# A token tower, linear attention and MLP on eight cores: token ids loaded as one row and spread by a product, row numbers by iota, the scaling of the norm shared by two engines, loads recut, a new order of steps

## The chip, the cores and the metric

The kernel runs on the eight cores of one Trainium2 chip. Each core takes 4 of the 32 sequences and shares nothing with the others. The time is that of the slowest core, in device microseconds (us). Engines are called PE (TensorE), DVE (VectorE), ACT (ScalarE), POOL (GpSimd) and SP (SyncE, which issues DMAs here).

## What is computed

32 sequences of 256 token ids go through a two-layer tower of width 128 with 256 output logits; the logits then go through a linear attention (16 heads of 64) and a gated MLP (hidden 768), each as a residual.

```python
x = embed[tokens] + PE                       # ids 0..255, width 128
for i in range(2):
    h = ln(x)*s1 + b1
    q, k, v = h@wq+bq, (h@wk+bk)/4, h@wv+bv  # 8 heads of 16
    k, v = causal_conv(sb, k), causal_conv(sb, v)
    gates = relu(Z @ gk + gb)**2 + EPS       # Z = outer product of v and k
    o = q @ cumsum(gates*Z) / (cumsum(gates) + EPS)
    x = x + (o / max(norm(o), EPS)) @ wo + bo
    x = x + gelu((ln(x)*s2 + b2) @ ff1 + c1) @ ff2 + c2
h = ln(x)*sf + bf; h = h @ out_k + out_b
h = h + linear_attention(layernorm(h))
h = h + (silu(g @ wg.T) * (g @ wu.T)) @ wd.T     # g = layernorm(h)
```

## The kernel before

A core's 4 sequences are two **streams** of 2 sequences, 512 tokens each, kept as four tiles of 128 tokens by 128 features. All work is cut into **steps**, named `(step, stream, layer or index, part)`, in the list `ORDER`. Every engine walks the whole list and issues what it has in each step; so one list sets the order on PE, DVE, ACT, POOL and SP, and each engine works strictly in that order and waits on semaphores. The last numbers of an entry are the PSUM banks. `KEEP_BUSY` names steps ahead of which PE runs so many products whose result is not used (L1622, 128x128, two records each). They are called fillers below.

The steps that the change and the prediction touch:

- `hot` (L541, DVE) compares the ids with the row numbers `number` and makes a one-hot matrix for each half of the vocabulary. The ids come as int32, copied into all 128 partitions by a broadcasting DMA (L497). `number` is a part of the constants `columns`.
- `look` (L853, PE) multiplies the one-hot matrices with the embedding, 16 products a stream. `embed` (L548, DVE) adds the position table.
- `stats` (L598 to L606, DVE), `pow` (L520, POOL) and `xn` (L613, DVE) are the norm; `turn` (L902, PE) transposes it with `ident`, `high` (L775, ACT) and `low` (L622, DVE) split it in two parts for products in fp32r. The final norm's `xn` is consumed the same way.
- `kv_high`/`kv_low` and `q_high`/`q_low` (L764 ACT, L556 DVE) scale and split the weights of `raw_kvq`; `kv_bias`, `q_bias` (L863, L873, PE) and `kv_add`, `q_add` (L574, DVE) fold the norm's offset in; `q_parts` is L581.
- `kv` (PE), `kv_out` (L631, DVE), `conv` (L937 and L942, PE), `gate_mul`, `gated` (L642 to L664, DVE), `qk` (L992, PE), `mask` (L686, DVE), `av` (L1009, PE), `chain` (L696 to L714, DVE), `f1` and `gelu` (L826, ACT), `f2` (L1071, PE).
- `bias` (L528, POOL) adds a bias to `x` once `xn` has been read. `w_high` (ACT), `w_low` (POOL) and `w_int` (DVE) prepare the weights of the second half.

DMAs at the start, in order. On SP: ids of stream 0, `raw_kvq`, ids of stream 1, `taps`, `rows`, `raw_late`, `ff2` twice, then the matrices of the second half. On ACT: `table` (embedding and positions together, 256 KB), `columns` (30 KB), `ident` (64 KB), `masks` (384 KB). The last matrix, `W_oT`, waits on SP until all the weight preparation of the tower has been done.

Of the kernel before, what the change touches and what calls it, by code (L numbers as in the profile page):

```python
# [52 lines left out]
START_UP = ("hot", "look", "kv_high", "kv_low", "kv_bias", "kv_add", "q_high", "q_low", "q_bias", "q_add", "q_parts",  # L53
# [6 lines left out]
    ("hot", 0, 0, 0), ("q_bias", 0, 0, 0, 7), ("q_high", 0, 0, 0), ("q_add", 0, 0, 0), ("q_low", 0, 0, 0),  # L60
    ("hot", 1, 0, 0), ("look", 0, 0, 0, 4), ("look", 1, 0, 0, 3), ("kv_bias", 0, 0, 0, 2), ("embed", 0, 0, 0),
    ("stats", 0, 0, 0), ("kv_high", 0, 0, 0), ("embed", 1, 0, 0), ("pow", 0, 0, 0), ("kv_add", 0, 0, 0),
    ("xn", 0, 0, 0), ("turn", 0, 0, 0, 3), ("stats", 1, 0, 0), ("pow", 1, 0, 0), ("high", 0, 0, 0), ("low", 0, 0, 0),
    ("kv_low", 0, 0, 0), ("q_parts", 0, 0, 0), ("q", 0, 0, 0, 1), ("kv", 0, 0, 0, 7), ("xn", 1, 0, 0),
    ("kv", 0, 0, 1, 5), ("q_out", 0, 0, 0), ("kv_out", 0, 0, 0), ("turn", 1, 0, 0, 3), ("kv_out", 0, 0, 1),
    ("conv", 0, 0, 0, 0, 7), ("conv", 0, 0, 1), ("f1_bias", 0, 0, 0, 1), ("conv_out", 0, 0, 0),
    ("conv_out", 0, 0, 1), ("gate_spread", 0, 0, 0), ("high", 1, 0, 0), ("turn_v", 0, 0, 0, 5), ("vT_out", 0, 0, 0),
    ("low", 1, 0, 0), ("kv", 1, 0, 0, 2), ("kv", 1, 0, 1, 6), ("f1_add", 0, 0, 0), ("gate", 0, 0, 0, 1),
    ("kv_out", 1, 0, 0), ("kv_out", 1, 0, 1), ("qk", 0, 0, 0, 7, 0, 3, 2), ("conv", 1, 0, 0, 6, 5),
# [5 lines left out]
    ("qk", 1, 0, 1, 3, 2, 6, 7), ("f1_high", 0, 0, 0), ("mask", 1, 0, 1), ("norm", 0, 0, 0), ("sum", 0, 0, 0, 1),
    ("bias", 0, 0, 0), ("state", 1, 0, 0, 3), ("head_bias", 0, 0, 0, 5), ("av", 1, 0, 0, 7), ("av", 1, 0, 1),
    ("av", 1, 0, 2), ("chain", 0, 0, 0), ("state_low", 1, 0, 0), ("unit", 0, 0, 0, 6), ("head_add", 0, 0, 0),
    ("av", 1, 0, 3), ("apply", 1, 0, 0), ("unit_out", 0, 0, 0), ("floor", 1, 0, 0), ("wo", 0, 0, 0, 3),
    ("f1_low", 0, 0, 0), ("wo_out", 0, 0, 0), ("stats", 0, 1, 0), ("pow", 0, 1, 0), ("norm", 1, 0, 0),
# [10 lines left out]
    ("kv_out", 0, 1, 1), ("conv", 0, 1, 0, 4, 5), ("bias", 1, 1, 0), ("f2_out", 1, 0, 0), ("stats", 1, 2, 0),  # L90
    ("conv", 0, 1, 1), ("pow", 1, 2, 0), ("xn", 1, 2, 0), ("conv_out", 0, 1, 0), ("q", 0, 1, 0, 0),
    ("conv_out", 0, 1, 1), ("head_high", 0, 0, 0), ("head_low", 0, 0, 0), ("turn_v", 0, 1, 0, 4),
    ("vT_out", 0, 1, 0), ("turn", 1, 2, 0, 5), ("high", 1, 2, 0), ("low", 1, 2, 0), ("gate", 0, 1, 0, 2),
    ("kv", 1, 1, 0, 4), ("kv", 1, 1, 1, 3), ("gate_mul", 0, 1, 0), ("q_out", 0, 1, 0), ("qk", 0, 1, 0, 6, 0, 5, 1),
# [1614 lines left out]
```

## Time and profile before

| | |
|---|---|
| median of 3 runs | 268.73 us (268.54 to 268.91) |
| the profiled execution | 268.59 us |
| span of its slowest core (core 4) | 266.5 us |
| spans of its eight cores | 264.3 to 266.5 us |
| PE busy, DVE, ACT, POOL | 243.8 (91%), 160.0, 85.4, 55.3 us |

Times within the profile count from the first instruction of core 4. The busy time of PE holds the fillers. 2.1 us of the profiled execution's time lie outside the span.

### The profile page before, as it was taken

The page shows a single profiled execution, that of the slowest core. Times are in us where ns is not written, and L with a number is a line of the kernel's source. Part 1 is how long each engine was busy: PE and PEld are TensorE (multiplying, and loading weights), DVE is VectorE, ACT ScalarE, POOL GpSimd, SP SyncE. Part 2 cuts the span into 40 slices and gives each one's busy share as a digit, 9 for nine tenths or more (in the row PEclk, how much of TensorE's full clock was granted, in tenths as well). Part 3 has the DMA queues.
Part 4 walks back from the last instruction along what each step waited for, and adds up shares of the span by engine and source line. Part 5 has one row for each costly group of instructions (what it writes and reads, how often), then busy time and mean ns, then how long its engine had stood idle before and what let it go on. Part 6 is the DMA issues. An engine that isn't in the chain of part 4 may idle for free.

```text
span 266.5 us, 5585 instructions; the slowest of 8 cores (264.3 to 266.5 us)
## 1 busy us (share of the span) xinstructions
PE 243.8 (91%) x2274; PEld 212.0 (80%) x2274; DVE 160.0 (60%) x419; ACT 85.4 (32%) x160; POOL 55.3 (21%) x47
## 2 busy tenths in 40 slices
PE   8399899987999999789888999999999999999992
PEld 8398798776888878678877888898987889989881
DVE  0169369998556689886876557543278332483421
ACT  0302317220731641415033322503234523145250
POOL 3013000004230620021306921010010003053361
PEclk9869999999999999999999999999999999999998
DMA  7999910000000030000000000000000000000112
GB/s 105 318 324 341 334 74 2 0 2 0 2 2 2 10 150 2 0 2 1 0 2 0 0 2 2 2 0 0 2 4 0 2 0 4 0 0 2 39 39 79
DMA packets 3848, 12.37 MB, mean 46 GB/s; under 512 B 496, under 2 KB 1648, under 8 KB 3184
## 3 DMA queue, kind: packets, MB, share of 16 engines
q1 hardware_dynamic: 3248, 11.27, 13.2%
q10 hardware_dynamic: 576, 0.75, 1.1%
q8 instruction: 18, 0.29, 0.5%
q14 instruction: 6, 0.05, 0.1%
HBM read 10.98 MB, written 1.05 MB: 45 GB/s over the span
## 4 chain that ended last, share of the span: by engine, by line
PE 69%; DVE 19%; DMA 4%; issue 3%; POOL 2%; POOLq 1%; ACT 0%; DVEq 0%; ACTq 0%
PE ps L1566 8%; PE ps L1460 8%; PE ps L1461 7%; PE ps L1462 7%; DVE att L686 5%; DMA columns<-in_columns 4%; PE ps L1581 4%; PE ps L1071 3%; PE ps L1511 3%; PE ps L1527 3%; PE ps L853 3%; PE ps L831 2%; PE ps L937 2%; PE ps L832 2%; PE ps L833 2%
## 5 line engine op out<-in xcount | busy, mean ns | idle before, releaser
L520 POOL TENSOR_TENSOR rstd<-var,minus_half 128x4 f32<-128x4 f32 x10 | 10.2, 1018 | 103.9 <-DVE var L606 103.8
L1622 PE MATMUL ps<-ones 128*128 128x128 f32 x172 | 24.4, 292 | 3.2 <-DVE m L696 1.7
L1622 PEld LDWEIGHTS ps<-ones 128*128 128x128 f32 x172 | 22.4, 205 | 4.7 <-issue 3.4
L1283 POOL TENSOR_TENSOR hids_low<-hid,hids_high 128x512 fp32r<-128x512 f32 x12 | 15.5, 1300 | 37.2 <-ACT hids_high L1449 37.2
L686 DVE TENSOR_TENSOR att<-ps,masks 128x512 f32<-128x512 f32 x32 | 19.8, 681 | 2.3 <-PE ps L992 2.3
L1071 PE MATMUL ps<-w_f,wide 128*128 128x128 f32 x128 | 16.4, 278 | 0.4 <-issue 0.3
L1071 PEld LDWEIGHTS ps<-w_f,wide 128*128 128x128 f32 x128 | 15.3, 192 | 1.9 <-issue 1.1
L1364 DVE TENSOR_TENSOR hid<-silu,ps 128x512 f32<-128x512 f32 x12 | 8.1, 686 | 11.1 <-PE ps L1566 5.2
L613 DVE TENSOR_SCALAR xn<-x,mv,rstd 128x128 f32<-128x128 f32 x40 | 12.3, 369 | 4.1 <-POOL rstd L520 3.9
L826 ACT ACTIVATE wide<-ps,columns 128x512 f32<-128x512 f32 x16 | 10.6, 688 | 10.6 <-PE ps L833 10.5
L1264 POOL TENSOR_TENSOR brstd<-bvar,minus_half 128x4 f32<-128x4 f32 x4 | 4.0, 1009 | 47.8 <-DVE bvar L1302 47.8
L1460 PE MATMUL ps<-wv_high,gram_high 128*128 128x512 f32 x32 | 13.1, 411 | 0.0
L1581 PE MATMUL ps<-wd,hids_high 128*128 128x256 f32 x48 | 12.0, 286 | 0.9 <-POOL hids_low L1283 0.9
L1462 PE MATMUL ps<-wv_high,gram_low 128*128 128x512 f32 x32 | 12.6, 394 | 0.0
L1461 PE MATMUL ps<-wv_low,gram_high 128*128 128x512 f32 x32 | 12.6, 394 | 0.0
L528 POOL TENSOR_TENSOR x<-x,rows 128x512 f32<-128x512 f32 x8 | 11.2, 1398 | 5.2 <-DVE xn L613 5.2
L1581 PE MATMUL ps<-wd,hids_low 128*128 128x256 f32 x48 | 11.8, 282 | 0.0
L775 ACT ACTIVATE xT0h<-ps 128x512 fp32r<-128x512 f32 x5 | 3.0, 597 | 27.4 <-PE ps L902 27.4
L1442 ACT ACTIVATE silu<-ps 128x512 f32<-128x512 f32 x12 | 7.2, 599 | 11.8 <-PE ps L1566 6.0
L1581 PEld LDWEIGHTS ps<-wd,hids_high 128*128 128x128 f32 x48 | 9.1, 190 | 1.6 <-POOL hids_low L1283 1.3
L1449 ACT ACTIVATE hids_high<-hid 128x512 fp32r<-128x512 f32 x12 | 7.5, 633 | 7.2 <-PE ps L1581 7.2
L992 PE MATMUL ps<-wide,vT 32*128 32x256 f32 x128 | 9.4, 400 | 0.3 <-DVE m L696 0.3
(262 smaller groups left out, 657.4 us busy)
## 6 DMA issues: line engine op xcount, KB each, us to landing
taps<-in_taps SPq DMA_DIRECT2D x1, 1024.0 KB, 13.4
raw_wv<-in_W_vT SPq DMA_DIRECT2D x1, 1024.0 KB, 17.2
raw_wq<-in_W_q SPq DMA_DIRECT2D x1, 1024.0 KB, 20.7
wk<-in_W_kT SPq DMA_DIRECT2D x1, 1024.0 KB, 24.2
wo<-in_W_oT SPq DMA_DIRECT2D x1, 1024.0 KB, 5.9
out<-bxn SPq DMA_DIRECT2D x4, 256.0 KB, 2.4
...
```

Of the source, the lines that this page charges most:

```text
L528: pool.tensor_tensor(x[s][:], x[s][:], bias.unsqueeze(1).to_broadcast([P, J, D]), ALU.add).then_inc(x_step[s], 1)
L613: ins = dve.tensor_scalar(xn[s][:, j, :], x[s][:, j, :], mv[s][:, j, 0:1], rstd[s][:, j:j + 1], ALU.subtract, ALU.mult)
L686: dve.tensor_tensor(masked[:, :, PAIR * g:PAIR * g + PAIR, :], bank("qk", s, l, j, g)[:].rearrange("p (n r t) -> p n r t", n=2, r=PAIR), c ...
L826: act.activation(gl[s][:, j, :], bank("f1", s, l, j)[:], ACT.Gelu_apprx_tanh, bias=b_f1[:, l, j:j + 1]).then_inc(gl_made[s], 1)
L1071: ins = pe.matmul(out[:, D * j:D * j + D], gl[s][:, f, P * j:P * j + P], w_f2[l][:, f, :], start=(f == 0 and j == 0), stop=(f == FC - 1), ...
L1283: pool.tensor_tensor(hids[1][:, halves, :], hid[:, half, :], hids[0][:, halves, :].bitcast(F32), ALU.subtract).then_inc(hid_low[s], 1)
L1460: pe.matmul(out, lhsT[0], rhs[0], start=start, stop=False, **kw)
L1461: pe.matmul(out, lhsT[0], rhs[1], start=False, stop=False, **kw)
L1462: return pe.matmul(out, lhsT[1], rhs[0], start=False, stop=stop, **kw)
L1566: ins = pe.matmul(out[:], w[:, k, P * b:P * b + P], x[:, k, :], start=(k == half == 0), stop=(k == KC - 1 and half == 1))
L1581: ins = pe.matmul(out, hids[half][:, halves, P * j:P * j + P], wd[:, b, :], start=(b == half == 0 and j % 2 == 0), stop=(b == HC - 1 and h ...
L1622: pe.matmul(bank(*name)[:, 0:P], ones[:], ones[:], start=True, stop=True)
```

## The change

1. **Ids.** All 1024 ids of a core come by one DMA of 4 KB into one partition. DVE turns them to fp32r (step `ids`), a product on PE with a row of ones spreads them over the partitions into a PSUM bank (step `spread`), and `hot` reads that bank. The row numbers are made by an `iota` on POOL, so `hot` waits for no constants.
2. **Loads.** `table` is cut in `embed` and `pos` (128 KB each); `ident` is a part of `columns` (now 94 KB), which moves from ACT's queue to SP's, second behind the ids.
3. **Norm.** In the tower, `xn` of tiles 0 and 1 stays on DVE; tiles 2 and 3 are done by ACT as `rstd * x + shift`, where DVE first makes `shift = -mean * rstd` (128x2). `turn` waits for each half. `bias` on POOL waits for both. The norms of the second half (`b_xn`) are as before.
4. **Fillers** multiply zeros in place of ones; 62 calls in place of 86.
5. **Order.** `ORDER` is new throughout.

```diff
-    ident = spare_room.take("ident", [P, P])
+    number = sb("number", [P, VC])
+    zeros = spare_room.take("zeros", [P, P])
+    one_row = sb("one_row", [1, P], F32R)
-    def load_ids(eng, s):
-        eng.dma_start(ids[s][:], a["token_ids"][s].unsqueeze(0).to_broadcast([P, TOK])).then_inc(ids_in[s], 16)
...
-        load_ids(sp, 0)
+        sp.dma_start(ids[:], a["token_ids"].unsqueeze(0)).then_inc(ids_in, 16)
+        sp.dma_start(columns[:], a["columns"]).then_inc(columns_in, 16)
...
+        pool.iota(number[:], [[P, VC]], base=0, channel_multiplier=1, allow_small_or_imprecise_dtypes=True)\
+           .then_inc(pool_begun, 1)
...
+            dve.tensor_copy(ids_row[s][:], ids[:, s, :]).then_inc(prep, 1)
...
-                dve.tensor_scalar(hot[s][:, v, :], ids[s][:], number[:, v:v + 1], None, ALU.is_equal)\
+                dve.tensor_scalar(hot[s][:, v, :], bank("ids", s)[:], number[:, v:v + 1], None, ALU.is_equal)\
...
-            for j in range(J):
+            dve.scalar_tensor_tensor(out=shift[s][:], in0=mv[s][:, J // 2:J, 0], scalar=-1.0,
+                                     in1=rstd[s][:, J // 2:J], op0=ALU.mult, op1=ALU.mult).then_inc(xn_made[s], 1)
+            for j in range(J // 2):
...
-        act.dma_start(table[:], a["table"]).then_inc(table_in, 16)
-        act.dma_start(columns[:], a["columns"]).then_inc(columns_in, 16)
-        act.dma_start(ident[:], a["ident"]).then_inc(table_in, 16)
+        act.dma_start(embed[:].rearrange("p v d -> p (v d)"), a["embed"]).then_inc(embed_in, 16)
+        act.dma_start(pos[:].rearrange("p c d -> p (c d)"), a["pos"]).then_inc(pos_in, 16)
...
+        elif step == "xn":
+
+            act.wait_ge(xn_made[s], 2 * l + 1)
+            for j in range(J // 2, J):
+                ins = act.activation(xn[s][:, j, :], x[s][:, j, :], ACT.Identity,
+                                     bias=shift[s][:, j - J // 2:j - J // 2 + 1], scale=rstd[s][:, j:j + 1])
+            ins.then_inc(ln_act[s], 1)
...
+            pe.matmul(claim(pe, "ids", s)[:], one_row[:], ids_row[s][:], start=True, stop=True).then_inc(pe_begun, 1)
```

What the list does is seen in rows of the order. **DVE at the start**, before; `hot` is L541, `x` L548, `w_q` and `w_kv` are weights:

```order
1 L532 MEMSET ones 128x128
2 L541 TENSOR_SCALAR hot_128<-ids_126,columns 128x512 x2
3 L574 TENSOR_TENSOR columns<-columns,ps 128x2
4 L556 SCALAR_TENSOR_TENSOR w_q0l<-raw_kvq,columns,w_q0h 128x128
5 L556 SCALAR_TENSOR_TENSOR w_q1l<-raw_kvq,columns,w_q1h 128x128
6 L541 TENSOR_SCALAR hot_129<-ids_127,columns 128x512 x2
7 L548 TENSOR_TENSOR x_77<-ps,table 128x512
```

and after, to the norm of stream 0:

```order
3 L549 CAST one_row<-ones 1x128
4 L555 CAST ids_row_132<-ids 1x512
5 L555 CAST ids_row_133<-ids 1x512
6 L563 TENSOR_SCALAR hot_134<-ps,number 128x512 x2
7 L563 TENSOR_SCALAR hot_135<-ps,number 128x512 x2
8 L570 TENSOR_TENSOR x_79<-ps,pos 128x512
9 L620 BN_STATS stats_83<-x_79 128x6 x4
10 L625 BN_AGGR mv_85<-stats_83 128x2 x4
11 L628 TENSOR_SCALAR var_87<-mv_85 128x4
12 L578 SCALAR_TENSOR_TENSOR w_kv0l<-raw_kvq,columns,w_kv0h 128x256
```

The q weights have left the start; w_kv, which stood behind the norm's split, stands between the statistics and `xn`.

**PE at the start**, before and after (`ones` or `zeros` are fillers, `columns,raw_kvq` the q bias, `raw_kvq,columns` the kv bias):

```order
1 L1622 MATMUL ps<-ones 128x128 x18
2 L873 MATMUL ps<-columns,raw_kvq 128x1 x2
3 L853 MATMUL ps<-table,hot_128 128x128 x8
4 L853 MATMUL ps<-table,hot_129 128x128 x8
5 L863 MATMUL ps<-raw_kvq,columns 128x256 x2
6 L1622 MATMUL ps<-ones 128x128 x7
7 L902 MATMUL ps<-ident,xn_79 128x128 x4
8 L1622 MATMUL ps<-ones 128x128 x7
```

```order
1 L1657 MATMUL ps<-zeros 128x128 x4
2 L879 MATMUL ps<-ids_row_132,one_row 128x512
3 L1657 MATMUL ps<-zeros 128x128
4 L879 MATMUL ps<-ids_row_133,one_row 128x512
5 L888 MATMUL ps<-embed,hot_134 128x128 x8
6 L888 MATMUL ps<-embed,hot_135 128x128 x8
7 L1657 MATMUL ps<-zeros 128x128
8 L908 MATMUL ps<-columns,raw_kvq 128x1 x2
9 L937 MATMUL ps<-columns,xn_81 128x128 x4
```

No bias product stands ahead of `look` any more, and 32 filler calls ahead of the first kv product have become 8.

**ACT around the first gelu**, before and after (`wide` from `columns` is gelu, `xTh` the split):

```order
37 L826 ACTIVATE wide_117<-ps,columns 128x512 x4
38 L775 ACTIVATE xT1h<-ps 128x512
39 L826 ACTIVATE wide_118<-ps,columns 128x512 x3
```

```order
41 L856 ACTIVATE wide_121<-ps,columns 128x512 x2
42 L798 ACTIVATE xn_82<-x_80,shift_92,rstd_90 128x128 x2
43 L856 ACTIVATE wide_121<-ps,columns 128x512 x2
44 L805 ACTIVATE xT1h<-ps 128x512
45 L856 ACTIVATE wide_122<-ps,columns 128x512 x3
```

ACT's part of the norm of stream 1 now stands between two gelus of stream 0.

## Rows read from the trace of the kernel before

**Rows 1.** The page: engines, and the granted clock of PE in 40 slices

```profile
PE 243.8 (91%) x2274; PEld 212.0 (80%) x2274; DVE 160.0 (60%) x419; ACT 85.4 (32%) x160; POOL 55.3 (21%) x47
PEclk9869999999999999999999999999999999999998
```

**Rows 2.** Busy time by stretch, columns as named; last row the fillers alone

```profile
core 4: us, PE busy (x) PEld busy (x) DVE busy (x) ACT busy (x) POOL busy (x), PEclk, DMA share, GB/s
59.00:147.00 88.00, 78.39 (x743) 67.55 (x744) 65.15 (x201) 30.00 (x53) 22.39 (x18) 1.00 0.04 13
147.00:262.00 115.00, 114.06 (x1002) 98.83 (x1002) 56.61 (x117) 40.14 (x74) 27.38 (x20) 1.00 0.02 6
...
59.00:147.00 88.00, 13.42 (x98) 12.11 (x98) 1.00 0.04 13
```

**Rows 3.** The chain of waits: start us, us, what

```profile
1.14 10.09 DMA columns<-in_columns
...
12.18 6.69 PE ps L853 x32
...
28.25 2.02 PE ps L937 x16
...
59.11 0.88 DVE stats L598 x4
```

**Rows 4.** DMA issues, us to landing last; the ids' two; bytes moved early

```profile
out<-bxn SPq DMA_DIRECT2D x4, 256.0 KB, 2.4
raw_kvq<-in_raw_kvq SPq DMA_DIRECT2D x1, 384.0 KB, 9.9
masks<-in_masks ACTq DMA_DIRECT2D x1, 384.0 KB, 13.5
table<-in_table ACTq DMA_DIRECT2D x1, 256.0 KB, 7.3
...
DMA to landing us min/median/max: 7.4/8.8/10.2
...
0.00:8.00 8.00, 5.91 (x36) 5.75 (x36) 0.17 (x1) 0.00 (x0) 2.06 (x7) 1.00 0.73 128
```

**Rows 5.** The timeline of the start: start us, us, engine, line, operation

```profile
11.25 0.88 DVE L541 TENSOR_SCALAR hot<-ids,columns 128x512 f32<-128x512 int32 x2 [10.27 <-DMA columns<-in_columns]
...
16.01 0.69 DVE L548 TENSOR_TENSOR x<-ps,table 128x512 f32<-128x512 f32 x1 [1.45 <-PE ps L853]
16.74 0.87 DVE L598 BATCH_NORM_STATS2 stats<-x 128x6 f32<-128x128 f32 x4
...
18.49 1.02 POOL L520 TENSOR_TENSOR rstd<-var,minus_half 128x4 f32<-128x4 f32 x1 [15.89 <-DVE var L606]
...
20.45 1.11 DVE L613 TENSOR_SCALAR xn<-x,mv,rstd 128x128 f32<-128x128 f32 x4
...
22.09 0.60 ACT L775 ACTIVATE xT0h<-ps 128x512 fp32r<-128x512 f32 x1 [8.17 <-PE ps L902]
```

**Rows 6.** PE in two stretches of 2 us; PEclk is the granted clock

```profile
15.00:17.00 2.00, 2.00 (x12) 2.00 (x11) 0.95 (x3) 0.00 (x0) 0.00 (x0) 0.50 0.92 305
21.00:23.00 2.00, 2.00 (x20) 1.99 (x19) 1.82 (x13) 0.60 (x1) 0.00 (x0) 1.00 0.95 323
```

**Rows 7.** The timeline of DVE from the first mask

```profile
37.24 2.48 DVE L686 TENSOR_TENSOR att<-ps,masks 128x512 f32<-128x512 f32 x4 [1.19 <-PE ps L992]
39.64 0.68 DVE L642 TENSOR_TENSOR sq<-ps,kc 128x512 f32<-128x512 f32 x1
...
41.65 0.76 DVE L664 SCALAR_TENSOR_TENSOR gk<-gate,kc 128x256 f32<-128x256 f32 x2
...
56.96 0.75 DVE L556 SCALAR_TENSOR_TENSOR w_f10l<-raw_late,columns,w_f10h 128x512 fp32r<-128x512 f32 x1
```

**Rows 8.** The timeline of POOL and of DVE at 79 us

```profile
78.83 1.28 POOL L528 TENSOR_TENSOR x<-x,rows 128x512 f32<-128x512 f32 x1
...
78.90 2.06 DVE L613 TENSOR_SCALAR xn<-x,mv,rstd 128x128 f32<-128x128 f32 x4 [1.12 <-POOL rstd L520]
```

More of the change, by code:

```diff
@@ L59 @@
 ORDER = [
[L60 to L69, printed above, removed]
@@ L75 @@
[L75 to L79, printed above, removed]
@@ L90 @@
[L90 to L94, printed above, removed]
@@ new lines @@
+    ("kv_high", 0, 0, 0), ("hot", 1, 0, 0), ("look", 0, 0, 0, 2), ("embed", 0, 0, 0), ("look", 1, 0, 0, 3),
+    ("stats", 0, 0, 0), ("kv_low", 0, 0, 0), ("pow", 0, 0, 0), ("embed", 1, 0, 0), ("xn", 0, 0, 0),
+    ("q_bias", 0, 0, 0, 4), ("turn", 0, 0, 0, 5), ("kv_bias", 0, 0, 0, 6), ("high", 0, 0, 0), ("stats", 1, 0, 0),
+    ("low", 0, 0, 0), ("kv", 0, 0, 0, 7), ("kv", 0, 0, 1, 0), ("kv_add", 0, 0, 0), ("pow", 1, 0, 0), ("xn", 1, 0, 0),
+    ("turn", 1, 0, 0, 1), ("kv_out", 0, 0, 0), ("kv_out", 0, 0, 1), ("q_high", 0, 0, 0), ("q_low", 0, 0, 0),
@@ new lines @@
+    ("conv", 0, 0, 0, 2, 3), ("conv", 0, 0, 1), ("high", 1, 0, 0), ("conv_out", 0, 0, 0), ("conv_out", 0, 0, 1),
+    ("low", 1, 0, 0), ("kv", 1, 0, 0, 5), ("q_add", 0, 0, 0), ("q_parts", 0, 0, 0), ("kv", 1, 0, 1, 6),
+    ("bias", 1, 0, 0), ("turn_v", 0, 0, 0, 7), ("q", 0, 0, 0, 0), ("q", 1, 0, 0, 1), ("vT_out", 0, 0, 0),
+    ("gate_spread", 0, 0, 0), ("q_out", 0, 0, 0), ("gate", 0, 0, 0, 4), ("kv_out", 1, 0, 0), ("kv_out", 1, 0, 1),
+    ("conv", 1, 0, 0, 2, 3), ("gate_mul", 0, 0, 0), ("gated", 0, 0, 0), ("qk", 0, 0, 0, 5, 6, 7, 0),
@@ L376, in token_tower @@
     gk_heads = [t[:].rearrange("p j (q r) (u e) -> p (j q) (r u) e", r=PAIR, e=HD)[:, :, ::PAIR + 1, :] for t in gk]
-    table_in, columns_in, masks_in, raw_in, taps_in, rows_in, f2_in = [sem(n + "_in") for n in (
-        "table", "columns", "masks", "raw", "taps", "rows", "f2")]
-    begun, zeroed, w_bias, w_high = sem("begun"), sem("zeroed"), sem("w_bias"), sem("w_high")
-    prep = sem("prep")
+    ids_in, embed_in, pos_in, columns_in, masks_in, raw_in, taps_in, rows_in, f2_in = [sem(n + "_in") for n in (
+        "ids", "embed", "pos", "columns", "masks", "raw", "taps", "rows", "f2")]
+    prep, pool_begun, pe_begun, w_high = [sem(n) for n in ("prep", "pool_begun", "pe_begun", "w_high")]
     passed = sem("passed")
@@ L426, in claims @@
         out = []
-        if step in bias_at:
-            out.append(("bank", ("bias", step), prep, prep_at[step.replace("bias", "add")]))
+        if step in ("kv_bias", "q_bias", "f1_bias", "head_bias"):
+            out.append(("bank", ("bias", step), prep, prep_at[step.replace("bias", "add"), 0]))
+        elif step == "spread":
+            out.append(("bank", ("ids", s), prep, prep_at["hot", s] + VC - 1))
         elif step == "look":
@@ L1615, in keep_busy @@
         def keep_busy(pe, step, s, b, n):
-            begun, ones = tower.filler
-            pe.wait_ge(begun, 1)
+            prep, zeros = tower.filler
+            pe.wait_ge(prep, 1)
             name = (tower.claims if step in of_tower else claims)(step, s, b, n)[0][1]
@@ L1621, in keep_busy @@
             for _ in range(KEEP_BUSY[step, s, b, n]):
[L1622 removed]
+                pe.matmul(bank(*name)[:, 0:P], zeros[:], zeros[:], start=True, stop=True)
         @block.tensor
```

345 lines of the change are left out of this document (184 added, 161 removed).

## The prediction

> **What bounds the kernel now.** I read the page first: PE is busy 91% of the span, at its full clock in all slices but two early ones [rows 1]. Then the busy times by stretch. From 147 to 262 us PE is busy for 114.06 of 115 us, almost none of it fillers: nothing but less PE work shortens that. From 59 to 147 us it is busy for 78.39 of 88, of which 13.42 are fillers, so 9.6 us idle and 13.4 filled, 23.0 us in which PE has nothing useful to do [rows 2]. Then the chain of waits, for the start: until 11.25 us nothing happens but the wait for `columns`, which `hot` needs for its row numbers; `look` runs to 18.87 us and the first convolution starts at 28.25 [rows 3]. `look` takes 6.69 us for 32 records, 0.21 each [rows 3], and the clock row says why: 0.50 of 2.4 GHz, so 1.2 GHz, after PE had had nothing since its fillers (5.91 us of the first 8 [rows 4]), and full again by 21 us [rows 6]. Last the timeline of DVE from 37.24 us, the first mask: it is a closed row of work until the statistics at 59.11 [rows 3, 7]. So a time won before 37 us is carried through whole, if DVE and PE then find the same work.
>
> **The ids.** The new `hot` waits for a 4 KB load, a cast, a product and the iota. The nearest landing on empty queues is 2.4 us (256 KB out); the ids of before, first on SP too, took 7.4 to 10.2 us, as 128 copied rows [rows 4]. The new load is the first on its queue and small, so I take 2.4: it lands at 3.1 us (bounds 3.1 and 8.1). POOL's iota is not in the trace; its nearest rows are the 1.02 us of the power [rows 5] and the 2.06 us of all POOL work before 8 us [rows 4], so it is done by 3 us, under the ids' load. Cast: 0.5 us, from the 0.88 for two `hot` [rows 5]. Spread, 512 columns: about 0.4 us at the low clock, twice the 0.21 of a `look` record. The first half of `hot` now reads PSUM: between the 0.44 us of before and the 0.69 of an addition that reads PSUM [rows 5]; I take 0.69. That gives 4.9 us. It is a row that speaks against the change: by 0.44 it would be 4.65, and `look` gains nothing, since it waits for the embedding. The Trainium skill (VectorE: DVE Perf Modes, Why PSUM operands drop a tier) has a rule that speaks against this change: a DVE operation loses its faster fp32 mode when an operand lies in PSUM; by that rule too the value is the higher of the two.
>
> **The embedding.** It is first on ACT's queue, half as big as `table`, which landed after 7.3 us [rows 4]. In the first 8 us 128 GB/s moved [rows 4], so embedding, ids and `columns` (226 KB) are 1.8 us of traffic on top of 2.4: 5.0 to 5.3 us. I take 5.3 (bounds 3.1 and 8.0). `look` then starts at 5.3 where it started at 12.18. The Trainium skill (DMA: Bandwidth & Descriptors, Anatomy of one DMA) gives a fixed cost near 2.0 us and little more for a load of this size; by it the estimate for the landing would be 3.0 us, `look` would start behind `hot` at 4.9, and 0.4 us more would be gained. Whether the trace agrees is open: 2.4 us for the late transfers does, 7.3 for the early ones does not.
>
> **The start, step by step.** 16 records of `look` at 1.2 GHz are 3.4 us: 8.7 for stream 0, 12.1 for stream 1. x: 9.5. Statistics to the variance 1.6 us (16.74 to 18.49 less a gap): 11.1; the power 1.0: 12.3 [rows 5]. Meanwhile DVE does w_kv (1.0) and x of stream 1 (0.7, behind `look` at 12.1): 12.9. w_kv hangs on `raw_kvq`: it landed after 9.9 us at 11.1; now 0.5 MB less lies ahead and beside it, and 1.0 MB had moved by 8 us [rows 4], so 8.2, plus 2.2 for a table load and two activations: in time. If it still lands at 11.1, everything after slips by 2.1 us, since w_kv stands ahead of `xn` on DVE. `shift` and two tiles on DVE, two on ACT: 0.9 us for the 1.11 of four on DVE [rows 5]: 13.8. Transposes 0.6, split high 0.6 [rows 5], statistics of stream 1 in between on DVE, split low: 15.9. kv products 1.7 and kv_out 1.4: the first convolution starts at 19.0 in place of 28.25, **9.3 us earlier**. `masks` landed 13.5 us after an issue at 2.1 [rows 4], at 15.6, and is wanted at 15.9; `taps` landed as early and is wanted at 19.0.
>
> **Behind the convolution.** Before, q and its weights were done by then; now the two q products (1.5 us) lie behind it, but the gate, not q, is what DVE waits for there. Convolution 3.1, kv of stream 1 1.4, transpose 0.6, q 1.5, gate 1.1: the gate product ends at 26.7. Before, DVE did mask, then gate work, ending at 42.4 [rows 7]; after, gate work first (39.64 to 42.41, 2.8 us) to 29.5, mask 2.5 us more from 29.8: 32.3. **10.1 us earlier.** The rest to the statistics is the same work, f1's weights included, 16.9 us where it was 16.7: 49.2 for 59.11, **9.9 us earlier**. The q weights and q_parts (2.3 us on DVE) hide under the convolution, where DVE waits; were that cover gone they would cost 2.3.
>
> **From there on.** head_bias (0.7 us of PE) is moved to behind this point: +0.7. The second half has the same products. The slack of 23.0 us is the open quantity: the list is new, and rows cannot tell how it closes; fillers behind this point are about as many as before (54 calls for 50). I take no change, with -4 and +4 as bounds. Ten norms hand half their `xn` to ACT. Each saves 0.2 us on its path at most, and on a few only is PE waiting. One counts more: at 78.90 us four tiles took 2.06 us in place of 1.11, beside a POOL addition of 1.28 us [rows 5, 8]; half of that exposure goes. Together -0.5 (bounds +1.0, if ACT comes late, and -2.0). `W_oT` now waits on SP for head_add, which stands behind the head products; it is 5.9 us of load wanted some 25 us later, and only the sends are queued behind it: nothing. The iota and the zeros as fillers: nothing.
>
> **Sum.** 268.6 (profiled execution) - 9.9 + 0.7 - 0.5 = **258.9 us**. The median of the runs was 0.1 above the profiled execution: 259.0.
>
> **Rivals.**
> - *The loads are late as before.* The first load of ACT's queue took 7.3 us, whatever was asked for, and `raw_kvq` lands at 11.1. `look` would start at 8.1, 2.8 later, x of stream 1 ends at 15.7, the first convolution at 21.8. 268.6 - 7.1 + 0.2 = 261.7. For it: both first loads took over 7 us. Against: both were broken in 128 rows of 2 KB.
> - *The new list closes the slack.* A fifth of the 23.0 us, 4.6, goes: 254.4. For it: `xn` is cheaper on DVE. Against: as many fillers remain.
> - *The new list opens slack,* by 4: 263.
> - *Slower than before: ACT as the new bound.* ACT works in order. `xn` of stream 1 stands between two gelus of stream 0; those then wait for statistics, power and `xn`, and f2 on PE for them. One such wait is at most the 2.8 us from 16.74 to 19.51 [rows 5]; ten norms have it. Fillers are issued all the same, so only the 9.6 us of idle time [rows 2] would take such waits up: from the seventh full wait on, (9.7 + 9.6) / 2.8, the gain is eaten. Eight of them give 268.6 - 9.7 + 22.4 - 9.6 = 271.7. Against: ACT is busy for 85 of 266 us [rows 1], and most of these gelus have their own late input.
> - *Nothing is gained:* the convolution's start was not what the end hung on. 268.6. Against: the closed chain of rows 7.
>
> **Chances.** Forecast 0.60 (256.5 to 261), late loads 0.15, closed slack 0.09, opened slack 0.11, slower 0.04, nothing 0.01. The range 255.0 to 263.5 leaves out the last two and the ends of the slack cases. About 0.2%, 0.5 us, is what a measurement of this kernel tells from no change. Faster 0.95, same 0.01, slower 0.04.
>
> **What would show it.** Right: `look` starts at 5 to 6 us, at 1.2 GHz; the first convolution at 18 to 20 us; the first statistics of layer step 1 at 48 to 51; from 147 us on, shifted by 10, PE as full as before. Wrong: a wait of DVE for `raw_kvq`'s weights ahead of `xn`, or of ACT for `shift` between gelus; PE idle and filler time between the first statistics and the second half's first product away from 23 us; a half clock past 19 us, which would cost up to 2 us in kv and convolution.

## The result

| | before | after |
|---|---|---|
| median of 4 runs each | 268.63 us (268.36 to 268.91) | 271.72 us (271.24 to 272.47) |
| profiled execution | 268.59 us | 271.43 us |
| spans of its eight cores | 264.3 to 266.5 us | 265.9 to 269.6 us |

The ratio is 1.0117, with an interval of 1.0089 to 1.0145: the kernel is 1.2% slower, where 259.0 us and 0.96 were predicted. The page of after, core 6, against [rows 1]:

```profile
span 269.6 us, 5511 instructions; the slowest of 8 cores (265.9 to 269.6 us)
...
PE 246.7 (91%) x2228; PEld 215.5 (80%) x2228; DVE 162.2 (60%) x413; ACT 94.6 (35%) x180; POOL 54.4 (20%) x48
## 2 busy tenths in 40 slices
...
PEclk9999995589999999977977999999999999999998
```

PE has 46 instructions fewer and is busy 2.9 us longer, and the clock row has what before did not: two slices at 0.5, which are 40 to 54 us, one at 0.8 behind them, and four at 0.7 between 115 and 148 us. The times of the start came as forecast. DVE and PE of after, core 6, start us, us, engine, line, operation:

```profile
4.16 2.78 DVE L563 TENSOR_SCALAR hot<-ps,number 128x512 f32<-128x512 f32 x4 [0.70 <-PE ps L879]
9.16 0.69 DVE L570 TENSOR_TENSOR x<-ps,pos 128x512 f32<-128x512 f32 x1 [2.23 <-PE ps L888]
```
```profile
5.42 5.43 PE L888 MATMUL ps<-embed,hot 128*128 128x128 f32 x32
...
18.56 2.02 PE L972 MATMUL ps<-wide,taps 128*128 128x128 f32 x16 [0.53 <-issue]
```

`hot` from PSUM takes 0.69 us each (2.78 for the four), `look` starts at 5.42 and the first convolution at 18.56 us (28.25 in [rows 3], 19.0 forecast). The loss is behind 33 us. By stretch, core 6 of after, columns as in [rows 2]; the row behind the dots is of the fillers alone:

```profile
56.00:147.00 91.00, 80.19 (x725) 70.47 (x725) 62.24 (x189) 34.55 (x65) 20.98 (x16) 0.92 0.04 13
147.00:262.00 115.00, 115.00 (x1024) 100.03 (x1022) 57.42 (x121) 42.06 (x77) 22.74 (x19) 1.00 0.02 6
...
56.00:147.00 91.00, 15.92 (x104) 14.85 (x104) 0.92 0.04 13
```

From 147 us PE is full, as before; in front of it 10.8 us are idle and 15.9 filled, 26.7 for 23.0 before, and part of the useful work runs at half clock.

Spans differ by core, so the runs are compared by means over the cores of the profiled execution. In some runs pairs of cores had a lower clock in the whole program (some 279 us in place of 262); those cores are left out of the means (six are left in e1, e3, e4 and e17, four in e13, e15 and e16), and for these runs no ratio is given. From one execution of a kernel to the next such a mean varies by a standard deviation of 0.1 to 1.0 us (267.8 to 269.0 in the four of after), so a difference below about 1 us says little. Two marks cut the program in three: the first power of layer step 1 (`rstd` number three on POOL, 1.7 us behind its statistics) and the first power of the second half (`brstd`). All in us:

| run | first mark | between | behind | span | time, ratio to before |
|---|---|---|---|---|---|
| before | 60.0 | 80.1 | 125.5 | 265.6 | 268.6 |
| after | 56.6 | 87.5 | 123.6 | 267.8 | 271.7, 1.0117 [1.0089, 1.0145] |
| e1_low_later | 50.7 | 90.0 | 123.6 | 264.3 | |
| e2_fill_gap | 55.4 | 87.8 | 123.9 | 267.1 | 1.0121 [1.0078, 1.0165] |
| e3_xn_on_dve | 56.9 | 87.1 | 123.8 | 267.7 | |
| e4_old_list | 60.6 | 87.0 | 125.5 | 273.0 | |
| e5_lows_apart | 51.2 | 84.9 | 126.1 | 262.2 | 266.1, 0.9872 [0.9828, 0.9916] |
| e6_lows_fill | 50.6 | 83.3 | 126.3 | 260.2 | 265.3, 0.9843 [0.9792, 0.9894] |
| e7_bias_early | 50.4 | 81.2 | 126.0 | 257.6 | 261.7, 0.973 [0.9661, 0.9799] |
| e8_new_start | 53.6 | 86.6 | 125.5 | 265.6 | 269.1, 1.0006 [0.9988, 1.0023] |
| e9_start_no_split | 54.1 | 79.9 | 125.7 | 259.7 | 262.9, 0.978 [0.9764, 0.9796] |
| e10_more_fill | 51.0 | 81.0 | 126.3 | 258.4 | 261.5, 0.973 [0.9713, 0.9748] |
| e11_best_no_split | 51.8 | 81.9 | 126.4 | 260.2 | 263.8, 0.9817 [0.9795, 0.984] |
| e12_one_operand | 54.7 | 87.7 | 123.7 | 266.1 | 270.9, 1.006 [1.0032, 1.0088] |
| e13_first_low | 50.0 | 87.2 | 123.7 | 260.9 | |
| e14_second_low | 56.6 | 85.0 | 125.5 | 267.2 | 270.9, 1.0077 [1.0061, 1.0094] |
| e15_biases_only | 53.7 | 85.0 | 123.6 | 262.4 | |
| e16_old_list_biases | 54.5 | 79.7 | 125.6 | 259.9 | |
| e17_low_and_biases | 50.0 | 84.8 | 123.9 | 258.7 | |

The time is that of the slowest core: the mean span grew by 2.2 us, the time by 3.1.

So after is ahead by 3.4 us at the first mark, where 9.9 were forecast, loses 7.4 between the marks, and gets 1.9 back behind them. The first loss, in core 6, POOL, DVE and PE:

```profile
35.74 2.35 POOL L1305 TENSOR_TENSOR wv_low<-raw_wv,wv_high 128x1024 fp32r<-128x1024 f32 x1 [16.92 <-ACT wv_high L1491]
38.04 1.27 POOL L542 TENSOR_TENSOR x<-x,rows 128x512 f32<-128x512 f32 x1
```
```profile
35.58 0.24 DVE L678 TENSOR_SCALAR gate<-gate,columns 128x32 f32<-128x32 f32 x1
35.86 2.27 DVE L680 TENSOR_TENSOR gate<-gate 128x32 f32<-128x32 f32 x1
38.17 1.76 DVE L687 SCALAR_TENSOR_TENSOR gk<-gate,kc 128x256 f32<-128x256 f32 x2
```
```profile
40.19 1.19 PE L1007 MATMUL ps<-gk,vc 128*128 128x128 f32 x4 [2.71 <-DVE gk L687]
```
```profile
37.00:44.00 7.00, 4.29 (x28) 4.09 (x31) 5.48 (x8) 2.30 (x4) 2.31 (x2) 0.68 0.01 2
44.00:52.00 8.00, 8.00 (x72) 6.73 (x68) 5.99 (x19) 0.44 (x2) 0.00 (x0) 0.50 0.00 0
```

A multiplication of 32 elements per partition takes 2.27 us, until POOL's subtraction (the list's `w_low`) ends; two `gk` take 1.76 for 0.76 beside POOL's addition (`bias`). PE stands for 2.71 us, and what follows runs at 1.2 GHz.

### The profile page after: what moved, and what is told of

Same layout as the page of the kernel before. It is cut to its first block, busy times and chain, and to the rows that moved or that the text cites. A ratio compares the mean times of both kernels' runs of the same rounds, so it can differ in the third digit from the quotient of the medians.

```text
span 269.6 us, 5511 instructions; the slowest of 8 cores (265.9 to 269.6 us)
## 1 busy us (share of the span) xinstructions
PE 246.7 (91%) x2228; PEld 215.5 (80%) x2228; DVE 162.2 (60%) x413; ACT 94.6 (35%) x180; POOL 54.4 (20%) x48
## 3 DMA queue, kind: packets, MB, share of 16 engines
q1 hardware_dynamic: 3106, 10.85, 12.7%
## 4 chain that ended last, share of the span: by engine, by line
PE 70%; DVE 15%; issue 9%; POOL 3%; POOLq 1%; ACT 0%; DVEq 0%; ACTq 0%
PE ps L1601 8%; PE ps L1495 7%; PE ps L1496 7%; PE ps L1497 7%; DVE att L709 5%; PE ps L1616 4%; PE ps L1657 3%; PE ps L1106 3%; PE ps L1546 3%; PE ps L1562 3%; PE ps L861 3%; POOL rstd L533 3%; PE ps L862 2%; PE ps L863 2%; PE ps L1027 2%
## 5 line engine op out<-in xcount | busy, mean ns | idle before, releaser
L533 POOL TENSOR_TENSOR rstd<-var,minus_half 128x4 f32<-128x4 f32 x10 | 11.0, 1098 | 90.2 <-DVE var L628 90.2
L1657 PE MATMUL ps<-zeros 128*128 128x128 f32 x124 | 20.5, 314 | 1.3 <-DVE ones L547 1.3
L1657 PEld LDWEIGHTS ps<-zeros 128*128 128x128 f32 x124 | 18.6, 224 | 2.2 <-DVE ones L547 1.2
L798 ACT ACTIVATE xn<-x,shift,rstd 128x128 f32<-128x128 f32 x20 | 8.8, 486 | 23.7 <-DVE shift L634 23.7
L937 PE MATMUL ps<-columns,xn 128*128 128x128 f32 x40 | 7.5, 303 | 9.4 <-DVE xn L637 9.4
L856 ACT ACTIVATE wide<-ps,columns 128x512 f32<-128x512 f32 x16 | 10.8, 685 | 14.5 <-PE ps L863 14.4
L1399 DVE TENSOR_TENSOR hid<-silu,ps 128x512 f32<-128x512 f32 x12 | 8.2, 684 | 12.1 <-PE ps L1601 7.7
L937 PEld LDWEIGHTS ps<-columns,xn 128*128 128x128 f32 x40 | 4.4, 147 | 11.6 <-issue 10.4
L1370 DVE COPY t<-ps 128x512 f32<-128x512 f32 x8 | 5.4, 690 | 13.6 <-PE ps L1497 11.6
L1616 PE MATMUL ps<-wd,hids_high 128*128 128x256 f32 x48 | 12.1, 287 | 1.0 <-POOL hids_low L1318 1.0
L1044 PE MATMUL ps<-att,gk 128*32 128x128 f32 x256 | 10.1, 311 | 1.6 <-DVE att L709 1.6
L542 POOL TENSOR_TENSOR x<-x,rows 128x512 f32<-128x512 f32 x8 | 10.1, 1265 | 3.8 <-ACT xn L798 3.8
```

The costliest lines, as they stand in the source:

```text
L533: pool.tensor_tensor(rstd[s][:], var[s][:], minus_half[:], ALU.pow)\
L856: act.activation(gl[s][:, j, :], bank("f1", s, l, j)[:], ACT.Gelu_apprx_tanh, bias=b_f1[:, l, j:j + 1]).then_inc(gl_made[s], 1)
L937: ins = pe.transpose(out[:, P * j:P * j + P], xn[s][:, j, :], ident)
L1616: ins = pe.matmul(out, hids[half][:, halves, P * j:P * j + P], wd[:, b, :], start=(b == half == 0 and j % 2 == 0), stop=(b == HC - 1 and h ...
L1657: pe.matmul(bank(*name)[:, 0:P], zeros[:], zeros[:], start=True, stop=True)
```

## The experiments

The theory (A): an operation of DVE that has all its operands in SBUF stands still while POOL runs an operation on SBUF; the new list puts such operations of POOL beside such operations of DVE that PE waits for; and the clock then lengthens the loss. The rival (B): the new list has the slack itself, from its order. (A) is put too widely, as the last sections show: some operations with all operands in SBUF are not stopped.

**First: one subtraction later, the gap filled, the split undone, the old list.** In e1 `w_low` 0 is moved:

```diff
-    ("av", 0, 0, 3), ("w_low", 0, 0, 0), ("qk", 1, 0, 0, 4, 2, 1, 5),
+    ("av", 0, 0, 3), ("qk", 1, 0, 0, 4, 2, 1, 5),
...
-    ("bias", 0, 1, 0),
+    ("bias", 0, 1, 0), ("w_low", 0, 0, 0),
```

> One entry of the list moved: POOL's subtraction for the first half of W_v (2.35 us) goes from beside stream 0's and 1's gate work at 36 us to behind the bias of layer step 1 at 69 us. Theory A (POOL's long operation stretches DVE's gate multiplication from 0.19 to 2.27 us and gk from 0.76 to 1.76; PE then stands still for 2.7 us and its clock falls to half for the work behind): the 2.71 us wait at the state product goes, PE's clock stays full from 37 to 56 us, the first statistics of layer step 1 come at 49.5 to 51 in place of 56.50, and the time falls by 3 to 6 us to 265.5 to 268.5; the second cold stretch at 110 us may stay. Rival B (the new list itself has the slack, POOL only filled a wait that is there anyway): statistics within 1 us of 56.5, time 271 to 272.

Measured: first mark 5.9 us earlier than in after, span 264.3 for 267.8, both as A expects. But the stretch between the marks grew by 2.5. DVE and POOL of e1, core 4:

```profile
58.95 1.22 DVE L629 SCALAR_TENSOR_TENSOR shift<-mv,rstd 128x2 f32<-128x2 f32 x1 [1.12 <-POOL rstd L528]
60.09 2.71 DVE L632 TENSOR_SCALAR xn<-x,mv,rstd 128x128 f32<-128x128 f32 x2
```
```profile
58.88 1.27 POOL L537 TENSOR_TENSOR x<-x,rows 128x512 f32<-128x512 f32 x1
60.11 2.35 POOL L1300 TENSOR_TENSOR wv_low<-raw_wv,wv_high 128x1024 fp32r<-128x1024 f32 x1
```

The subtraction met two tiles of `xn`, 2.71 us for 0.60, and PE stood for 2.38 us ahead of the transposes. The same cost had moved with it: this speaks for A more clearly than the gain.

In e2, `KEEP_BUSY` has ("state", 1, 0, 0): 18 more.

> The kernel after with 18 more fillers ahead of stream 1's state product of layer 0, where PE stood still for 2.71 us; POOL's operation stays where it is. Theory A in two parts: the stretched gate work still comes 3 us late, but the clock stays full behind it, so the work from 40 to 56 us is not doubled: first statistics at 52 to 53.5, time lower by 2 to 4 us, 267.5 to 269.5. Rival (the standstill is not what lowers the clock, or fillers of zeros do not hold it): clock again 0.5 to 0.7 from 44 to 52 us, time unchanged or up to 1 us higher.

Measured: a miss in the time, 1.0121 for 1.0117. In core 5, the slowest, the fillers held the clock over the gap (1.00 from 44 to 50 us), but the next gap came behind them. PE and two stretches of e2, core 5:

```profile
48.75 0.66 PE L1070 MATMUL ps<-columns,sq 128*128 128x128 f32 x4 [1.03 <-DVE sq L732]
```
```profile
44.00:46.00 2.00, 2.00 (x32) 1.98 (x34) 1.08 (x5) 0.00 (x0) 0.00 (x0) 1.00 0.00 0
...
52.00:54.00 2.00, 2.00 (x31) 1.55 (x24) 1.42 (x4) 0.44 (x2) 0.00 (x0) 0.50 0.00 0
```

In five of the eight cores the cold stretch was put off, not taken away. In cores 0, 2 and 3 it was gone. POOL and DVE of e2, core 3, and all of its 37 to 56 us:

```profile
35.66 2.36 POOL L1300 TENSOR_TENSOR wv_low<-raw_wv,wv_high 128x1024 fp32r<-128x1024 f32 x1 [16.94 <-ACT wv_high L1486]
...
53.22 1.02 POOL L528 TENSOR_TENSOR rstd<-var,minus_half 128x4 f32<-128x4 f32 x1 [13.98 <-DVE var L623]
```
```profile
35.77 2.29 DVE L675 TENSOR_TENSOR gate<-gate 128x32 f32<-128x32 f32 x1
38.10 1.76 DVE L682 SCALAR_TENSOR_TENSOR gk<-gate,kc 128x256 f32<-128x256 f32 x2
```
```profile
37.00:56.00 19.00, 17.92 (x212) 16.99 (x211) 17.19 (x51) 3.83 (x8) 3.26 (x3) 1.00 0.00 1
```

So these three cores have the stop of DVE at full clock, and they part the two costs. Taken from the start of stream 0's gate multiplication (28 to 30 us) to the first mark, they need 25.5 us each; after needs 26.3 to 30.4 (mean 27.6), and a list without the stop (e13 below, cores 2, 3, 6 and 7) 21.6.

In e3, `xn` is written as before: four `tensor_scalar` on DVE, no `shift`, nothing on ACT.

> The split of the norm's scaling undone: all four tiles on DVE, no shift, ACT does nothing in it. Theory A: the split matters little; the addition of POOL that stretches shift (1.2 to 2.3 us for 0.16) then stretches the tiles as before; within 0.7 us of after, 271 to 272.4. Rival C (the extra step, shift ahead of both halves, is a cost of the new kernel on ten norms): 1.5 to 3 us faster, 268.5 to 270.

Measured: 267.7 for 267.8; over all executions 267.2 for 268.2. In this list the split costs 1 us at most. e4 takes the first 40 entries of the new list and then the old one:

> The code, the loads and the first 40 entries of the new list (to the first kv product of stream 1), then the old list with its banks and its fillers. Theory A and rival B both say that the start's lead of 9 us then lives: first statistics of layer step 1 at 49 to 51, PE at full clock throughout, time 258.5 to 261.5, as predicted for the kernel after. If it is the code, the loads or the split that lose the lead, and not the list: 266 to 271.

Measured: mean span 273.0 us, slower than both, and no test: `f1_bias` waited for a bank that `q` still held (PE stood 2.05 us), DVE then stood 8.4 us for `f1_bias`. A mixture of two lists has conflicts of its own.

**Second: both subtractions, fillers, additions; and the start alone.** e5 moves `w_low` 0 behind ("bias", 0, 2, 0), at 87 us, and `w_low` 2 behind `w_low` 3:

```diff
-    ("gelu", 0, 1, 1), ("w_low", 0, 2, 0), ("f1", 0, 1, 3, 2),
+    ("gelu", 0, 1, 1), ("f1", 0, 1, 3, 2),
...
-    ("turn", 1, 4, 0, 1), ("w_low", 0, 3, 0),
+    ("turn", 1, 4, 0, 1), ("w_low", 0, 3, 0), ("w_low", 0, 2, 0),
```

> Two entries of the new list moved: POOL's subtraction for the first half of W_v goes to 87 us, where DVE does only additions that read PSUM, and that for the first half of W_q from beside shift at 116 us to behind the other half at 154 us. In the run before this one the first of them, put at 60 us, made two xn tiles of DVE take 2.71 us for 0.60 and PE stand for 2.38 us. Theory A (a DVE operation whose operands all lie in SBUF does not proceed while POOL runs a long two-operand operation, one that reads PSUM does; PE's clock then falls in the gap): no DVE operation of 0.2 us above 1.3 us in the trace, first statistics of layer step 1 at 48 to 49 us in undisturbed cores, shift at 110 us 0.15 us instead of 2.29, half clock at 111 to 120 us shorter, 263 to 265.5 us. Rival B (the list's own slack): not below 267.

Measured: 266.1 us, 5.6 below after and already below before; a little above the range. e6 adds the fillers:

```diff
+             ("av", 1, 1, 2): 8, ("sum", 1, 1, 0): 5, ("turn", 0, 3, 0): 6, ("turn", 0, 4, 0): 10,
```

> The same two moves, and 29 more fillers in the gaps of the second cold stretch (8 ahead of the third product of the apply step of stream 1, 5 ahead of its sum, 6 and 10 ahead of the two transposes of xn). Theory A with its clock part: PE's clock stays full from 100 to 147 us, where fillers cost nothing because PE waits there, 1 to 2.5 us less than without them, 261.5 to 264. Rival (the clock there falls for another reason, or fillers push useful products back): the same or up to 1 us more.

Measured: 265.3, above the range. The intervals overlap, so the time alone does not show a gain; the stretch between the marks is 1.6 us shorter. e7 moves the additions:

```diff
-    ("pow", 1, 1, 0), ("xn", 1, 1, 0),
+    ("bias", 0, 1, 0), ("pow", 1, 1, 0), ("xn", 1, 1, 0),
```

and likewise ("bias", 1, 1, 0) ahead of ("pow", 0, 2, 0), ("bias", 0, 3, 0) ahead of ("stats", 1, 3, 0), ("bias", 0, 0, 0) behind ("bias", 1, 0, 0).

> The moves and fillers of the run before, and four bias additions of POOL (1.27 us each) placed ahead of the power of the other stream instead of right behind it, where they stand beside shift and make it 1.22 us for 0.16. Theory A: shift 0.16 us in most norms, the transposes of xn 1 us earlier on up to four norms, of which PE waits for two or three: 0.5 to 2 us less than without it. Rival: the additions hit another operation of DVE, or delay the power: no gain, or up to 1 us more.

Measured: 261.7, 3.6 less again; the intervals just overlap, but the mean span is 2.6 less, also more than the 0.5 to 2 expected. The ten `shift` of after (core 6) and of e7 (core 0), ns shortest, median, longest:

```profile
L634 DVE SCALAR_TENSOR_TENSOR shift<-mv,rstd x10: 153/385/2293, 12.8 to 156.0; 128x2 f32<-128x2 f32 x10
```
```profile
L630 DVE SCALAR_TENSOR_TENSOR shift<-mv,rstd x10: 151/160/1217, 12.9 to 140.3; 128x2 f32<-128x2 f32 x10
```

An operation on 2 elements per partition took up to 2.29 us; now half of them take 0.16 or less. The clock of the second cold stretch, in core 6 of after and core 0 of e7:

```profile
110.00:120.00 10.00, 4.98 (x71) 4.06 (x64) 7.91 (x18) 1.96 (x4) 3.52 (x3) 0.90 0.00 0
120.00:130.00 10.00, 10.00 (x56) 9.18 (x55) 4.30 (x15) 3.35 (x5) 1.07 (x1) 0.76 0.01 2
130.00:147.00 17.00, 13.75 (x83) 12.10 (x82) 11.26 (x40) 4.21 (x8) 4.37 (x4) 0.80 0.19 62
```
```profile
110.00:120.00 10.00, 10.00 (x76) 9.12 (x74) 7.03 (x29) 2.76 (x4) 1.02 (x1) 1.00 0.00 1
120.00:130.00 10.00, 8.00 (x61) 6.97 (x59) 6.96 (x18) 4.22 (x8) 2.34 (x2) 1.00 0.23 66
130.00:147.00 17.00, 14.80 (x96) 12.77 (x95) 10.74 (x26) 4.43 (x8) 7.76 (x5) 1.00 0.07 25
```

e8 is the new start alone, 29 entries of the new list and then the old one, with ACT's half of `xn` still in it:

> The code and loads of after, the first 29 entries of the new list (to the additions behind the kv products of stream 0), and the rest in the order of the old list with its banks and fillers: the new start alone. In the earlier mixture, cut at 40 entries, PE stood still at 25.7, 29.7 and 35 us for banks that the two lists use differently, and the lead was gone by the first statistics of layer step 1; here q stands ahead of the convolution again. If the start's lead is real and the old list has no collisions: convolution at 20 to 21 us, those statistics at 50 to 52, PE full clock from 21 us, time 260.5 to 263. If the old list's later waits take the lead: 266 or more.

Measured: 269.1, no gain, though the first mark is 6.4 us early. The lead is lost between the marks, 86.6 for 80.1. PE and ACT of e8, core 1:

```profile
84.13 0.66 PE L980 MATMUL ps<-columns,vc 128*128 128x128 f32 x4 [1.72 <-ACT kc L819]
...
117.19 1.88 PE L1060 MATMUL ps<-masks,sq 128*128 128x8 f32 x8 [1.94 <-ACT sq L841]
```
```profile
113.89 0.88 ACT L792 ACTIVATE xn<-x,shift,rstd 128x128 f32<-128x128 f32 x2 [10.88 <-DVE shift L628]
114.67 1.04 ACT L1485 ACTIVATE wv_high<-raw_wv 128x1024 fp32r<-128x1024 f32 x1
115.62 1.04 ACT L1485 ACTIVATE wq_high<-raw_wq 128x1024 fp32r<-128x1024 f32 x1
116.57 0.57 ACT L841 ACTIVATE sq<-ps 128x512 f32<-128x512 f32 x1
```

Here it is ACT. Its `xn` waits for `shift`, and two splits of weights and the `sq` that PE needs are queued behind it.

**Third: taking these apart.**

> The new start with the old list (the run that came out at 269.13 us), and the norm's four tiles all on DVE again. In that run the lead was 7.1 us until 88 us of before and was lost between 81 and 130 us: ACT, whose queue now holds xn between the split of stream 1's weights and the scaling of the apply step, let PE stand for 1.72 us at 84 us and for 1.94 us at 117 us, and the clock fell behind the second. Theory (the old list has no place for ACT's half of xn): both stops go, power of the last norms 7 us earlier than in before, 261.5 to 263.5. Rival (the lead is lost to something else, such as the loads or POOL): 267 to 269.5.

Measured: 262.9 us, ratio 0.978; between the marks 79.9, as in before (80.1). In the old list the split costs 6.2 us, and the new start without it gives 5.8, nearly all of its lead at the first mark (5.9). e11 does the same in the list of e7:

> The best list so far with the norm's four tiles all on DVE. It tells what the split is worth once POOL's long operations stand apart. By the trace each norm's tiles then take 1.11 us on DVE in place of shift and two tiles (0.15 + 0.6) beside ACT's 0.88: 0.2 us per norm of PE's waiting at most. Theory: within 0.7 us of the run with the split (261.7), either way. Rival from the old list (ACT's half is a burden wherever it stands): 1.5 us faster or more.

Measured: 263.8 with, 261.7 without this edit, and a mean span of 260.2 for 257.6: there the split gives about 2 us. The rival is refuted, and the size is above the 0.7 expected.

> The best list so far (both subtractions moved, four biases early, 29 fillers) with 20 fillers more, 6 ahead of the transposes behind the first chain (gap of 0.69 us at 42 us, behind which the clock fell in some cores) and 14 ahead of the last transposes of xn of stream 1 (gap of 2.09 us at 145 us). Clock theory: cores with the late cold stretch lose it, spread between cores below 2 us, 259.5 to 261. Rival: no gain, 261.7 or more.

Measured: 261.5, the same ratio as e7, in a narrower range of times (261.4 to 262.7 for 260.7 to 264.2). The added fillers gave nothing that shows in the median.

> The kernel after, with POOL's subtraction at 36 us (two SBUF operands, 2.35 us) replaced by a copy with one operand of the same 128x1024 size (1.04 us as the other such copy of POOL in this trace); the low part of this weight is then not the rest, so the output differs: the subtraction is what is left out. If any POOL operation on SBUF holds DVE: the gate multiplication at 36 us ends with the copy, 0.8 to 1.1 us instead of 0.19. If only a two-operand one does: 0.19 us. The bias behind it still holds gk (up to 1.3 us longer). Time 267 to 270, between after and the list with the subtraction moved away.

POOL and DVE of e12, core 1:

```profile
37.80 1.04 POOL L1301 TENSOR_SCALAR wv_low<-raw_wv 128x1024 fp32r<-128x1024 f32 x1 [17.35 <-ACT wv_high L1490]
```
```profile
37.91 0.97 DVE L675 TENSOR_TENSOR gate<-gate 128x32 f32<-128x32 f32 x1
```

A copy with one operand holds DVE too, for its own 1.04 us; DVE's 0.97 ends with it. This kernel leaves out the subtraction. The time, 270.9, is a little above the range: the addition behind still holds `gk`.

**Last: the shares.** Each edit alone on after:

> The kernel after with one entry moved: POOL's subtraction for the first half of W_v from 36 us to 87 us. The two moves together gave 5.6 us. Theory: this one has the larger share, since the gate work 3 us earlier keeps PE fed and its clock full until 48 us: first statistics of layer step 1 at 47.5 to 50.5 us, the stretched shift at 116 us stays, 266.5 to 268.5 us. Rival (the lead it saves is lost again at the second collision, by the clock): 269.5 or more.

Measured: span 260.9 for 267.8, 6.9 less where 3 to 5 were expected, and the first mark at 50.0, ten us ahead of before. The one entry takes both stops away: POOL works in order, and the addition that stood behind the subtraction at 38 us now runs at 18.52 us in core 7. In core 7 of e13 the gate multiplication is short, and the clock is full where it was half; the second cold stretch stays:

```profile
35.62 0.19 DVE L674 TENSOR_TENSOR gate<-gate 128x32 f32<-128x32 f32 x1
```
```profile
44.00:52.00 8.00, 7.94 (x93) 7.66 (x93) 7.45 (x29) 1.53 (x4) 1.02 (x1) 1.00 0.01 2
...
110.00:120.00 10.00, 9.94 (x59) 9.10 (x60) 4.47 (x15) 3.68 (x6) 1.28 (x1) 0.83 0.01 2
```

> The kernel after with the other entry moved alone: POOL's subtraction for the first half of W_q from 116 us to 154 us. Theory: shift takes 0.16 us in place of 2.29, xn and its transposes come 2.1 us earlier, PE stands for 0.7 us in place of 2.79 there; 1.5 to 3 us faster than after, 268.7 to 270.2. Rival (a later wait takes it up): 271 or more.

Measured: 270.9, 0.9 below after, less than expected: the stretch between the marks is 2.5 us shorter, the one behind 1.9 longer. The subtraction, wherever it goes, wants a place; at 154 us it costs nearly what it saved. In the same way e13, which leaves it where it was, has a mean span of 260.9, no worse than the 262.2 of e5, which moves both.

> The kernel after with only the four additions of POOL (1.27 us each) placed ahead of the other stream's power; both subtractions and all fillers stay. The same move on top of the others gave 3.6 us. One of the four is the addition at 38 us, which holds gk; but the subtraction at 36 us still holds the gate. Theory: 1.5 to 4 us faster than after, 267.7 to 270.2. Rival (they only helped with the subtractions away): 271 or more.

Measured: span 262.4 for 267.8, 5.4 less and more than expected; the addition at 38 us alone makes the first mark 2.9 us earlier, with the subtraction at 36 us still there.

> The kernel after with five entries of the list moved: the first subtraction of POOL to 87 us and the four additions ahead of the other stream's power; fillers as in after. If POOL's operations are the whole cause and the shares overlap through the clock (each alone keeps part of the same cold stretch away): 262 to 264.5 us, mean of the cores' spans 258.5 to 260.5. If the fillers were needed for the gain of the best list: 265 to 266.5.

Measured: span 258.7, as expected. The two edits alone gave 6.9 and 5.4, together 9.1 (7.0, 5.1 and 9.2 over all executions). They overlap ahead of the first mark, which comes at 50.0 in e13 and in e17: the first edit had freed `gk` already. With no filler added this is within 1.1 us of e7 (257.6).

> New start, old list, no split (262.87 us), with two of POOL's additions moved ahead of powers (the one that held a step of the first chain for 1.1 us at 55 us, and the one that held xn at 72 us) and 8 fillers ahead of the transposes of stream 0 at 112 us. If the rule holds in the old list too: 0.5 to 2 us faster, 261 to 262.4. If those operations had slack: 262.5 to 263.2.

Measured: 259.9 for 259.7 of e9, with five fillers more. No gain: in the old list those operations had slack.

## Why the prediction was wrong

Its sum was -9.9 + 0.7 - 0.5. Point by point:

- **The start: right to half a microsecond, in part by luck.** `look` at 5.42 (5.3), x at 9.16 (9.5), the first `xn` at 12.9 to 13.9, the first kv product at 15.94 (15.9), the convolution at 18.56 (19.0). The ids were read at 2.22 us in place of 3.1, and the casts and the product then took 1.9 us, 4.16 for the first `hot`, in place of 0.9. The terms as written, 3.1, 0.5, 0.4 and 0.69, add up to 4.7 and not to 4.9; that half of `hot` ended at 4.91. `look` did not wait for the embedding, which had landed by 3.2 us; it stood behind the product that spreads the ids of stream 1 (4.69 to 5.49). Its 16 products of stream 0 went at 0.21 us each, the pace that went with 0.50 in [rows 3, 6], as forecast, those of stream 1 at 0.11; it ended at 10.85 in place of 12.1, without effect, since x of stream 1 stood behind w_kv on DVE until 12.19. The clock row of after reads 1.00 over both paces; why it does is not shown.
- **"The rest to the statistics is the same work, 16.9 us": the first step that failed.** It is the same work on PE and DVE, but POOL's subtraction and addition lie beside it, which before stood at 92 and 62 us. The lead at the mark was 3.4 us. With the one entry moved it is 10.0 (60.0 to 50.0, e13): the term of -9.9 was worked out rightly for a list without the collision. The prediction weighed one addition, that of [rows 8], names the subtraction nowhere, and never asked where the new list puts either.
- **"I take no change, with -4 and +4 as bounds": the second.** Between the marks 7.4 us were lost, of which 0.7 are the moved head_bias. The runs account for most of it: the second subtraction 2.3 (e13 to e5, its opposite 2.4 behind the mark), the four additions 2.1 (e7), and 1.6 that the 29 added fillers of e6 bought back and that no moved entry did; what is left, 81.2, is 80.1 and head_bias to 0.4 us, which is within the scatter of such means. So the rival of a list that opens slack was true in kind, but 7 us deep, and through POOL more than through the order. This holds for these edits in this order; the shares change with it, as e17 shows.
- **The split, -0.5.** It depends on the list: within 1 us of nothing in after (e3), -2.1 us in time where POOL is out of the way (e11 against e7), +6.2 in the old list (e8 against e9). My reading of [rows 8] had the price in hand: four tiles 2.06 us for 1.11 beside a POOL addition of 1.28. I read it as two engines that slow each other somewhat, "half of that exposure goes". It is a full stop for POOL's whole operation, and `shift` stands ahead of both halves of `xn`, so the exposure was not halved: up to 2.1 us each.
- **The rival on the other side** gave the size (271.7) by luck and by the wrong engine. ACT was not the bound in after: PE waited 0.2 us for its gelus. It is in e8.
- **Behind the second mark** I had no change; after is 1.9 us shorter there, since the second subtraction no longer stands in this stretch.

The whole stop was in the trace of before, at a place where nothing waited. DVE and POOL, core 4:

```profile
61.60 0.19 DVE L710 SCALAR_TENSOR_TENSOR y<-yy,y 128x32 f32<-128x32 f32 x1
61.82 1.27 DVE L705 TENSOR_TENSOR yy<-y 128x32 f32<-128x32 f32 x1
```
```profile
61.78 1.26 POOL L528 TENSOR_TENSOR x<-x,rows 128x512 f32<-128x512 f32 x1
```

The Trainium skill (SBUF — State Buffer, Who interferes with whom) has the rule: VectorE and GpSimd share one pair of SBUF ports, held for a whole instruction; the second one blocks fully, if VectorE's operation has two inputs in SBUF or runs in a two-port mode. The traces agree: 0.19 us became 2.27, 0.60 became 2.71, and `h_out<-h_out,ps` and `hid<-silu,ps`, which read PSUM, kept their 0.68 to 0.69 us beside POOL's 2.54 in the second half of after. They also agree that it is narrower than (A): four BATCH_NORM_STATS2 of DVE, with one input, in SBUF, took 0.87 us in all (before, core 4, from 147.44 us) beside a subtraction of POOL that ended at 149.06, as much as those of [rows 5]. POOL's power is an exception, told below. The prediction had cited a neighbouring rule and not this one.

How much of the first loss is the stop of DVE and how much the clock: the stop itself is 3.1 us (2.08 and 1.00). From stream 0's gate multiplication to the first mark it is 21.6 us without the stop (e13), 25.5 with the stop at full clock (e2, cores 0, 2 and 3) and 27.6 in the mean of after. So 3.9 of the 6.0 us are the stop, with 18 fillers in it that may cost some of them, and 2.1 the cold stretch, 0.8 to 4.9 by core.

Open: why the fillers of e10 gave nothing, and whether e17 with fillers, the second subtraction left in its place, would do better than e7.
